# Gates and scan of a two-direction state-space layer: convolutions on TensorE, drives through diagonals of B

### Which function is being tuned?

```python
x, z = jnp.split(xz, 2, axis=1)
x = silu(dwconv(x, conv_w, conv_b, (D_CONV - 1, 0)))          # 4 taps
xd = jnp.einsum('bdl,kd->bkl', x, xproj_w)
dt, Bm, Cm = xd[:, :DT_RANK], xd[:, DT_RANK:DT_RANK + D_STATE], xd[:, DT_RANK + D_STATE:]
delta = jax.nn.softplus(jnp.einsum('brl,dr->bdl', dt, dtproj_w) + dtproj_b[None, :, None])
A = -jnp.exp(A_log)
dA = jnp.exp(jnp.einsum('bdl,dn->bldn', delta, A))
dBu = jnp.einsum('bdl,bnl,bdl->bldn', delta, Bm, u)
_, h = jax.lax.associative_scan(comb, (dA, dBu), axis=1)      # h = dA * h + dBu
y = jnp.einsum('bldn,bnl->bdl', h, Cm) + D[None, :, None] * u
out = y * silu(z)                                             # both directions are added
```

### What does the change do?

In the gates stage, three of the eight convolutions are products with diagonal tap matrices on TensorE. The other five stay with ScalarE and VectorE, in place in u. All that follows the exponential runs on VectorE in whole tiles of 2304 tokens; GpSimd only builds the tap matrices. In the scan stage the steps run one at a time. For three of the four state quads the drive is made by products of turned du (32 channels, stationary) with diagonals of B (moving), built once for each third of a direction and used by four channel tiles; the fourth quad keeps the scaled copies and the turns. There are four decay and three drive buffers, u, forward, gate and y are single, the forward result is added by TensorE, the gate is applied by VectorE out of PSUM, and the loads are issued at set items of a step.

```diff
+        PE_CONVS = [(0, 0), (1, 0), (1, 1)]
+        PE_TILES = 2
+        DVE_CONVS = [(0, 1), (0, 2), (0, 3), (1, 2), (1, 3)]
+        U_ORDER = [(0, 1), (0, 0), (0, 2), (0, 3), (1, 2), (1, 3), (1, 0), (1, 1)]
+        XD_ORDER = [1, 0, 2, 3]
...
+            def convolve(n):
+                d, t = PE_CONVS[n]
+                for hf in range(2):
+                    wait_ring(pe, "conv", 2 * n + hf)
+                    for k in range(TAPS):
+                        at = (k if d == 0 else 2 * PAD - k) + hf * HALF
+                        for c in range(3):
+                            last = nc.tensor.matmul(banks("conv", 2 * n + hf)[:, c, :], dtap[:, t, k, :],
+                                                    xpad[:, t, at + c * THIRD:at + (c + 1) * THIRD],
+                                                    start=(k == 0), stop=(k == TAPS - 1))
+                    last.then_inc(conv_mm, 1)
...
+            def silu_product(n):
+                d, t = PE_CONVS[n]
+                for hf in range(2):
+                    act.wait_ge(conv_mm, 2 * n + hf + 1)
+                    out = u[:, d, t, :] if d == 0 else u[:, d, t, ::-1]
+                    act.activation(thirds(out[:, half(hf)]), banks("conv", 2 * n + hf), ACT.Silu,
+                                   bias=cols[:, 0, t:t + 1]).then_inc(silu_done, 1)
...
-            for d in range(DIRECTIONS):
-                for i, i1 in rounds(d):
-                    if i1 is not None:
-                        pool.wait_ge(clamp_done, i1 + 1)
-                        pool.wait_ge(big_done, i1 + 1)
-                        pool.tensor_tensor(big[:, half(i1)], big[:, half(i1)], logw[:, half(i1)],
-                                           ALU.add).then_inc(delta_done, 1)
-                    if i is not None:
-                        pool.wait_ge(log_done, i + 1)
-                        pool.wait_ge(low_done, i + 1)
-                        pool.tensor_tensor(logw[:, half(i)], logw[:, half(i)], low[:, half(i)],
-                                           ALU.add).then_inc(sum_done, 1)
-                    if i1 is not None and d == 0:
-                        make_du(pool, d, i1)
...
-                    if i1 is not None:
-                        dve.wait_ge(sum_done, i1 + 1)
-                        dve.wait_ge(bound_done, i1 + 1)
-                        step(dve.tensor_tensor(logw[:, half(i1)], logw[:, half(i1)], bound[:, half(i1)], ALU.max))
-                        dve.tensor_tensor(logw[:, half(i1)], logw[:, half(i1)], e[:, half(i1)],
-                                          ALU.min).then_inc(clamp_done, 1)
-                    if i is not None:
-                        dve.wait_ge(exp_done, i + 1)
-                        if i >= 2:
-                            dve.wait_ge(sum_done, i - 1)
-                        step(dve.tensor_scalar(low[:, half(i)], e[:, half(i)], 1.0, 1.0, ALU.add, ALU.subtract))
-                        dve.tensor_tensor(low[:, half(i)], e[:, half(i)], low[:, half(i)],
-                                          ALU.subtract).then_inc(low_done, 1)
-                        step(dve.tensor_scalar(bound[:, half(i)], e[:, half(i)], -0.5, 1.0, ALU.mult, ALU.add))
-                        dve.tensor_tensor(bound[:, half(i)], bound[:, half(i)], e[:, half(i)],
-                                          ALU.mult).then_inc(bound_done, 1)
-                    if d == 0 and j < DT:
-                        other_taps(1, j)
-                    if i1 is not None and d:
-                        make_du(dve, d, i1)
...
+            for i in range(TILES):
+                d, t = divmod(i, DT)
+                ei, li, bi = e[:, i % 2, :], logw[:, i % 2, :], big[:, i % 2, :]
+                dve.wait_ge(exp_done, i + 1)
+                step(dve.tensor_scalar(other[:, :], ei, 1.0, 1.0, ALU.add, ALU.subtract))
+                step(dve.tensor_tensor(other[:, :], ei, other[:, :], ALU.subtract))
+                dve.wait_ge(log_done, i + 1)
+                step(dve.tensor_tensor(li, li, other[:, :], ALU.add))
+                step(dve.tensor_scalar(other[:, :], ei, -0.5, 1.0, ALU.mult, ALU.add))
+                step(dve.tensor_tensor(other[:, :], other[:, :], ei, ALU.mult))
+                step(dve.tensor_tensor(li, li, other[:, :], ALU.max))
+                dve.tensor_tensor(li, li, ei, ALU.min).then_inc(clamp_done, 1)
+                dve.wait_ge(clamp_done, i + 1)
+                dve.wait_ge(relu_done, 2 * (i + 1))
+                dve.tensor_tensor(bi, bi, li, ALU.add).then_inc(delta_done, 1)
+                dve.wait_ge(delta_done, i + 1)
+                u_ready(dve, d, t)
+                dve.tensor_tensor(li, bi, u[:, d, t, :], ALU.mult).then_inc(du_done, 1)
...
-        DECAYS = 3
-        DRIVES = 2
-        DRIVE_BANK = 4
+        DECAYS = 4
+        DRIVES = 3
+        DRIVE_BANK = 2
...
+        TURNED = QUADS - 1
+        SLOTS = 5
+        BUILDS = BLOCKS * QUAD
+        COPIES_FROM, COPIES_UNTIL = 1, 12
+        FREE_ITEMS = [o for o in range(ITEMS, 2 * ITEMS)] + [o for o in range(2 * ITEMS + COPIES_UNTIL, 3 * ITEMS + 4)]
+        LATE_ITEMS = [o for o in range(3 * ITEMS + 5, 4 * ITEMS)]
+        READ_AT, GATE_AT = 6, 4
...
+        def build_block(eng, m, k, done):
+            eng.tensor_tensor(diag[:, diag_slot(0, m), k, :, :],
+                              ident[:, :].rearrange("p (o l) -> p o l", o=1).broadcast_to([P, QUAD, P]),
+                              tokens_b(0)[:, k, QUAD * m:QUAD * (m + 1)].rearrange("p (s o) -> p s o", o=1)
+                              .broadcast_to([P, QUAD, P]), ALU.mult).then_inc(done, 1)
...
                 for k in range(BLOCKS):
-                    last = nc.tensor.transpose(drive(n)[:, k * P:(k + 1) * P],
-                                               scaled[:, octet % 2, k, i, :, :].rearrange("p s c -> p (s c)"), ident[:, :])
+                    if m == TURNED:
+                        last = nc.tensor.transpose(drive(n)[:, k * P:(k + 1) * P],
+                                                   scaled[:, k, q % 2, g, :, :].rearrange("p s c -> p (s c)"), ident[:, :])
+                        continue
+                    for s in range(QUAD):
+                        last = nc.tensor.matmul(drive(n)[STRIP * s:STRIP * (s + 1), k * P:(k + 1) * P],
+                                                duT[:, q % 3, k, STRIP * g:STRIP * (g + 1)],
+                                                diag[:, diag_slot(row, m), k, s, :], start=True, stop=True)
                 last.then_inc(driven, 1)
...
+            def build(row, m, i):
+                k, s = divmod(i, QUAD)
+                if i == 0 and TURNED * row + m >= SLOTS:
+                    act.wait_ge(driven, last_drive(*divmod(TURNED * row + m - SLOTS, TURNED)))
+                n = QUAD * m + s
+                act.activation(diag[:, diag_slot(row, m), k, s, :], ident[:, :], ACT.Identity,
+                               scale=tokens_b(row)[:, k, n:n + 1]).then_inc(diag_act, 1)
...
+                pair = {0: duT[:, 0:2, k, :], 1: duT[:, 1:3, k, :], 2: duT[:, 2::-2, k, :]}[q % 3]
+                n = QUAD * TURNED + s
+                act.activation(scaled[:, k, :, :, s, :], pair.rearrange("p j (g c) -> p j g c", g=QUAD), ACT.Identity,
+                               scale=tokens_b(q // DT)[:, k, n:n + 1]).then_inc(copied, 1)
...
-                if octet + 1 < OCTETS:
-                    if i == 0:
-                        wait_scale(act, octet + 1)
-                    todo = scalar_copies(octet + 1)
-                    make_scaled(octet + 1, todo[i * len(todo) // OCTET:(i + 1) * len(todo) // OCTET])
-                if pair and o in READ_AT:
-                    read_sums(2 * pair - 2 + READ_AT.index(o))
-            for q in (len(STEPS) - 2, len(STEPS) - 1):
-                read_sums(q)
+                for i in copies_at(n):
+                    copy(q, i)
+                for row, quad, i in builds_at(n):
+                    build(row, quad, i)
+                if q and STEPS[q - 1][0] == 0 and o == READ_AT:
+                    read_sums(q - 1)
...
-                if pair and PAIRS[pair - 1][0] and o in MULTIPLY_AT:
-                    multiply_gate(2 * pair - 2 + MULTIPLY_AT.index(o))
-            for q in (len(STEPS) - 2, len(STEPS) - 1):
-                multiply_gate(q)
...
+            def multiply_gate(q):
+                dve.wait_ge(summed, QUADS * (q + 1))
+                dve.wait_ge(ends_in, ends_through(q))
+                dve.wait_ge(y_out, 16 * q)
+                dve.tensor_tensor(halves(y[:, ::-1]), ps[:, 0:2, 0:HALF], halves(gate[:, ::-1]),
+                                  ALU.mult).then_inc(sums_read, 1)
```

More of the change, by code:

```diff
@@ L569, in gates_stage @@
[L569 to L574, removed]
+        TURNS = 6
+        TURN_BLOCKS = TT // TURNS
@@ new lines, in gates_stage @@
+        turned_out = [sem(f"turned_out{half}") for half in range(2)]
+        tap_done, conv_done, conv_mm, silu_done, u_done = (
```

(211 more changed lines are left out.)

468 lines of the change are left out of this document (175 added, 293 removed).

### What does the profiler show before the change?

One profiled execution on the slowest core, in us unless ns is written; L12 is line 12 of the kernel. 1 busy time (PEld: TensorE's weight loads), 2 busy tenths in 40 slices (PEclk: granted clock), 3 DMA queues, 4 the chain that ended last, 5 costly groups with the idle time before them and its releaser, 6 DMA issues. The chain is left out here.

```text
span 2477.9 us, 47825 instructions; the slowest of 8 cores (2453.5 to 2477.9 us)
## 1 busy us (share of the span) xinstructions
PE 1808.5 (73%) x20140; PEld 1152.0 (46%) x20140; DVE 1413.4 (57%) x1332; ACT 1875.4 (76%) x2745; POOL 888.9 (36%) x459
## 2 busy tenths in 40 slices
PE   5689751752666766767767667488888888878999
PEld 3579720321444444434444455233333333337998
DVE  5577379995788888888888838200000000015675
ACT  3576365663999999999999906699999999962221
POOL 3000014742788888889999912100000000000000
PEclk7689865655799899898888988799999999997999
DMA  3001122324634343434534142300000000011111
GB/s 107 0 1 39 42 88 79 119 89 132 148 79 114 90 116 90 111 95 120 129 83 117 52 150 72 94 25 24 26 28 28 25 25 25 25 51 35 69 69 44
DMA packets 101878, 176.82 MB, mean 71 GB/s; under 512 B 14768, under 2 KB 64456, under 8 KB 100448
## 3 DMA queue, kind: packets, MB, share of 16 engines
q1 hardware_dynamic: 101664, 173.77, 25.0%
HBM read 119.92 MB, written 52.94 MB: 70 GB/s over the span
## 5 line engine op out<-in xcount | busy, mean ns | idle before, releaser
L1230 POOL TENSOR_TENSOR s_hc<-s_h,s_crep 128x768 f32<-128x768 f32 x384 | 698.2, 1842 | 123.8 <-DVE s_h L1270 121.2
L1830 ACT ACTIVATE s_probs<-s_ps 128x1536 f32<-128x1536 f32 (+1 forms) x512 | 623.1, 1374 | 20.5 <-PE s_ps L1886 19.7
L1128 PE MATMUL s_ps<-s_ident,s_scaled 128*128 128x128 f32 x2304 | 353.3, 299 | 266.1 <-DVE s_h L1270 234.5
L1162 ACT ACTIVATE s_scaled<-s_duT,s_bT 128x256 f32<-128x256 f32 x1136 | 495.7, 511 | 12.5 <-DMA s_duT<-duT 12.4
L1270 DVE TENSOR_TENSOR_SCAN s_h<-s_decay,s_carry,s_ps 128x768 f32<-128x768 f32 x256 | 452.2, 1803 | 74.1 <-PE s_ps L1128 46.3
L1128 PEld LDWEIGHTS s_ps<-s_ident,s_scaled 128*128 128x128 f32 x2304 | 272.9, 151 | 387.6 <-DVE s_h L1270 312.3
L1902 PE MATMUL s_ps<-s_probs,vaug 128*3 128x288 f32 (+7 forms) x6912 | 390.7, 336 | 0.0
L1201 ACT ACTIVATE s_decay<-s_delta,s_rates 128x768 f32<-128x768 f32 x384 | 360.1, 938 | 7.1 <-DMA s_delta<-delta 4.9
L1854 DVE COPY s_y<-s_ps 128x288 f32<-128x288 f32 x64 | 29.3, 458 | 587.2 <-PE s_ps L1902 587.2
L1878 PE MATMUL s_ps<-s_q,s_k 21*128 21x288 bf16 (+8 forms) x3456 | 200.9, 250 | 93.7 <-ACT s_probs L1830 86.4
L1878 PEld LDWEIGHTS s_ps<-s_q,s_k 21*128 21x128 bf16 x3456 | 96.0, 93 | 335.7 <-ACT s_probs L1830 296.2
(11 more groups left out here) (233 smaller groups left out, 2674.3 us busy)
## 6 DMA issues: line engine op xcount, KB each, us to landing
s_delta<-delta SPq DMA_DIRECT2D x96, 384.0 KB, 11.3
expert_raw<-in_W_dram SPq DMA_DIRECT2D x16, 1024.0 KB, 7.5
s_k<-kparts SPq DMA_DIRECT2D x128, 81.0 KB
u<-s_u SPq DMA_DIRECT2D x8, 1152.0 KB, 5.1
delta<-s_big SPq DMA_DIRECT2D x16, 576.0 KB, 3.8
duT<-xpad SPq DMA_DIRECT2D x16, 576.0 KB, 5.0
s_duT<-duT SPq DMA_DIRECT2D x12, 768.0 KB, 6.7
s_crep<-bc SPq DMA_DIRECT2D x96, 96.0 KB, 3.4
```

Of the source, the lines that this page charges most:

```text
L1128: last = nc.tensor.transpose(drive(n)[:, k * P:(k + 1) * P], scaled[:, octet % 2, k, i, :, :].rearrange("p s c -> p (s c)"), ident[:, :])
L1162: act.activation(dst, src, ACT.Identity, scale=by).then_inc(scaled_act, 1)
L1230: pool.tensor_tensor(hc[:, n % RING, :], h[:, n % RING, :], crep[:, m, :], ALU.mult).then_inc(weighted, 1)
L1830: act.activation(probs[:, n % PROBS, :, 0:width], ps[:, at:at + UNIT_BANKS, 0:width], ACT.Exp, scale=HEAD_DIM ** -0.5).then_inc(probs_done, 1)
```

### How long did it take before?

| | us |
|---|---|
| median of 3 runs (lowest, highest) | 2481.96 (2474.88, 2509.42) |
| profiled execution: time, span of its slowest core | 2479.67, 2477.9 |
| first and last tap product on VectorE (gates) | 305.4 to 426.1 |
| first and last turn into a drive (scan) | 621.1 to 1424.6 |

### What did the forecast say?

VectorE was to bound the gates (40 us saved) and TensorE the scan, at 2.0 to 2.1 us an item (30 us saved, plus about 10 from a third drive buffer): 2482 - 40 - 40 = 2402 us, range 2335 to 2490.

### What happened to the run time?

The edit saved 5.3% of the run time.

| | before | after |
|---|---|---|
| median, us (lowest, highest) | 2481.99 (2474.88, 2509.42) | 2347.53 (2338.39, 2354.83) |
| span of the profiled core, us | 2477.9 | 2348.3 |
| first scan item starts | 625.6 | 582.5 |
| last scan item starts | 1425.5 | 1298.0 |
| mean clock of TensorE by core | 0.863 to 0.877 | 0.911 to 0.926 |

The ratio is 0.9465, with a 95% interval of 0.9417 to 0.9514: 134 us less. In some executions one die or both ran at a lower granted clock and took longer; ratios and their intervals leave these out, the medians of the experiments take them in. The first scan item starts 43.1 us earlier, and the scan takes 717 us in place of 802, from the start of its first item to the end of its last (the last item adds 1.8 us). What follows the scan takes 1050.6 us before and 1048.5 after.

The account below looks back on a forecast made before the run.

Parts of the forecast that it names:

- The gates, forecast 40 us: Gates stage: VectorE binds; tap products, tile operations and waits take 255 to 265 us instead of about 300, 40 us saved.
- Two terms: Gates: some 20 us until the first exponential and 20 us where TensorE's convolutions hold up the next tile.
- ScalarE's load in the scan: Scan: ScalarE keeps 288 of 1136 copies (126 us) and gets at most 384 short diagonal builds (under 168 us).
- TensorE's load: Scan: TensorE takes over as bound; drive passes 552 us, other turns 88, sums 184, skip and forward about 60: 884 us.
- full-clock case: Scan: a never idle TensorE should be granted more clock; at the full clock its sum nears 700 us.
- the dear one: Scan: TensorE's sum of 884 us, priced at the strip sums' 0.31 ns a column, partly run at half clock.
- The third drive buffer: Scan: a third drive buffer saves about 10 us, on top of 30 us from 812 to some 785 us.
- The way to the other side: Scan: 128-column passes not overlapping four deep, or low clock; 2.5 us an item, scan 940, kernel 2570 us; slower 0.13.

### Why was the prediction right, and which of its terms were off?

The forecast was 2402 us, 2335 to 2490, and faster; the kernel takes 2347.53 us, 12.5 us inside the low end. The direction held, and so did the mechanism that ScalarE's relief shortens the scan; that TensorE then sets the pace, at 2.0 to 2.1 us an item, did not. The gain was 134 us where 80 were forecast: 43 for 40 in the gates, 85 for 40 in the scan, 2 behind it, and some 4 us are the difference between the medians and the profiled executions.

**The main cause.** 85 of the 134 us come from the scan. The scan was bound by ScalarE: 495.7 us of scaled copies (du times B) and 360.1 of decays. The change leaves 256.9 us of copies and builds of diagonals there and puts three quarters of the multiplication by B on TensorE, as products with diagonals. GpSimd, 1841 ns an item, then sets the pace: 717 us for 384 items, with GpSimd busy for 688.3 of them. With nearly all scaled copies left out of the old kernel, and nothing else changed, its scan fell from 802 us to 722 to 752, by core, with GpSimd busy for 570.57 of 600 us (ratio 0.9695 for the kernel), which shows that the copies were the bound and GpSimd the next one. Two conditions carry the new form: products that write different strips (quarters of 32 output partitions) overlap, and there are three drive buffers. With two drive buffers and three decay buffers in place of three and four the kernel took 2427.33 us, about as much as with the new gates and the old scan (2429.67).

**The gates, forecast 40 us.** They gave 43 us by the first scan's start, and 44 to 46 us when they were the only change (ratio 0.9814). VectorE's tap products took 2617 ns, within 2.6 to 3.1 us, and a tile took 20.9 us (355.99 to 376.90) where 22 were forecast. Two terms were off in opposite directions: VectorE waited 41.0 us for exponentials, 8.9 of it before the first and not 20, and 32 after that and not 20. That their sum, 41 for 40, came out right is luck. TensorE's convolutions were only a part of what held tiles up: the third tile waited 8.1 us behind one of them, but the fourth 11.1 us behind the x projection of the second direction, 10.49 us of products from 414.78 us on, when the convolutions had ended at about 391 us. The reading that VectorE's two-tensor operations are slowed beside GpSimd is borne out by the traces: the same subtraction took 3511 ns for half a tile beside it and 2559 ns for a whole one without it. The Trainium skill says so too (Advanced Engine Details and Errata, GPSIMD Details): GpSimd shares a read and a write interface with VectorE and conflicts with its instructions of two SBUF inputs. The trace agrees. VectorE's rows account for the gain: its tap products fell from 69.6 us to 38.9, and all its operations behind the exponential from 204.2 us to 165.3, although it took over what GpSimd had done, while its waits grew by some 28 us. What the three convolutions or the freed engine would give alone was not tried.

**ScalarE's load in the scan** was right: copies 127.7 us (126 forecast), builds 129.2 (under 168).

**TensorE's load was oversized, and this is the step that failed most.** The forecast had TensorE take over as the bound. It priced the 13824 passes of the drives at the rate of the strip sums (TensorE's sums over the states) before, 0.31 ns a column, 552 us, and 884 us with the rest. They took 410.1, and with 77.8 of turns (transposes of the scaled copies), 147.7 of sums, 37.6 of skip products (D times u) and 17.4 of adding the forward result the sum is 690.6 us. The rate came from sums that partly ran at 1.2 GHz: the granted clock before was 0.91 on the mean from 700 to 1100 us, with TensorE 68% busy. After, it is 1.00 in the same stretch, with TensorE over 91% busy, and the sums themselves fell from 184.0 to 147.7 us for the same passes. The forecast named this full-clock case, near 700 us, and then took a pace of 2.0 to 2.1 us an item, halfway to the dear one; measured are 1.87 us an item. That step is worth 785 - 717 = 68 us, less the 10 booked for the buffer, and less 10 more because the scan before took 802 us and not the 812 of the forecast. The 48 us left are, but for rounding, the 45 that the scan gained over its forecast of 40.

**The third drive buffer was undersized.** I booked about 10 us; taking it away (with one decay buffer) cost 80. The fault was to price the buffer by itself. On the old scan, with few TensorE passes, two buffers are enough for 722 to 752 us even with ScalarE freed. Beside a TensorE that is over 90% busy the third buffer hides strip sum and skip, 3.0 us in a row, behind two finished drives, each 1.8 us of work for VectorE, instead of one. That is how the trace with two buffers reads: VectorE's waits for these drives are 121.6 us there and 55.9 with three. So the buffer is not a term beside the relief of ScalarE but a condition of it.

**The way to the other side** (passes that don't overlap four deep, or a clock that stays low: 2.5 us an item and 2570 us) did not happen, but its condition was the right one. The passes do overlap four deep: four start within 20 ns of each other, the next four 109 ns later, and a pass costs 29.7 ns though it lasts 275. The Trainium skill (TensorEngine Tiling (Array Packing), Key Properties) says that different tiles of the array work independently and in parallel. The trace agrees for different strips. Where the products of the first strip were made twice, 3456 extra passes cost 104 ns each, and the kernel took 2650.23 us; the same number spread evenly over the four strips cost 27.5 ns each, and the kernel took 2411.49 us.

### What carries over to other kernels?

Moving work to an engine that is going to be nearly full can need more finished buffers ahead of the bound engine than before: count the longest stretch in which the loaded engine makes none (here 3.0 us) against what the waiting one has in hand (1.8 us a finished drive). Price narrow TensorE passes by the fullest strip of a round, not by the pass, and fill the strips evenly. When the load itself lifts the granted clock, rates read from an idling TensorE are too dear: scale them to the clock that the new load earns, and check that against a stretch in which the engine is busy.

### What did the runs show of the hardware?

Products in fp32 that write 32 output partitions, at clock 1.00: a strip starts a pass of 128 columns every 109 ns, and four strips do so side by side. A pass costs 27.5 to 29.7 ns where the four strips are filled evenly, and 104 ns where all the extra passes are on one strip, a factor of 3.5 to 3.8.

The weight loads run under passes. A stretch of the kernel after in which TensorE only makes drives (from and to, length, then the busy us of TensorE's products and weight loads, VectorE, ScalarE and GpSimd, then the granted clock, DMA share and GB/s):

```profile
904.00:906.00 2.00, 2.00 (x84) 2.00 (x76) 2.00 (x2) 1.76 (x6) 2.00 (x2) 1.00 0.32 38
```

Loads are under way for all of the 2.00 us, and so are products. The loads (110 ns each) do not stretch the passes: the pace of a strip is 109 ns for 128 columns here and 322 ns for the 384 columns of a strip sum, 0.85 and 0.84 ns a column. It is so without strips too: the skip products, which fill the whole array, start 322 ns apart, and the load of each next one (190 ns) starts 2 ns behind the pass before it. The Trainium skill (TensorE: Matmul & The Clock Gate, The mechanism) holds that a weight load overlaps with products under way only when its row group differs, and in the same section that a load into the background weight buffer is also pulled ahead of them. Here the loads of drives, sums and skip products use all 128 rows, so the row group is the same, and they overlap: the measurement decides against the first as it stands, and leaves room for the second.

GpSimd beside VectorE costs VectorE a factor of 2.7 on a product or difference with two SBUF inputs (3511 ns against 2559 / 2 = 1280 ns for half a tile), while the scans, which read one input from PSUM, last 1791 ns on the mean beside a GpSimd that never stops, and 1778 ns at the shortest.
